# Attention groups: another order of the side work over the 48 units

### What is the reference?

```python
q = apply_rotary_emb(q, cos, sin)
k = apply_rotary_emb(k, cos, sin)
scores = jnp.einsum('bhid,bhjd->bhij', q, k, preferred_element_type=jnp.float32) * scale
scores = jnp.where(causal, scores, -jnp.inf)
probs = jax.nn.softmax(scores, axis=-1).astype(x.dtype)
out = jnp.einsum('bhij,bhjd->bhid', probs, v, preferred_element_type=jnp.float32).astype(x.dtype)
out = out.transpose(0, 2, 1, 3).reshape(batch, seq_len, NUM_HEADS * HEAD_DIM)
out = jnp.einsum('btd,od->bto', out, wo, preferred_element_type=jnp.float32)
```

### What was edited?

The side items get other steps in the groups from the second on (qk, v, tr and wo also in the first). The evenly spread maxima, formerly one formula from step 8 to 39, follow a list of 36 steps from 8 to 40; the join goes from step 40 to 41. The transposes of the output of the first two heads are at 33 and 46 instead of 32 and 36. The rotary sums on GpSimd follow one step after their products instead of two, the split of q and k five steps after instead of six. New switches for delays and for the subtraction ahead of the side items are there, but empty or off, so that they change nothing.

```diff
-ROPE_LAG = 6
-SUM_LAG = 2
-REST_LAG = 6
+ROPE_LAG = 5
+SUM_LAG = 1
+REST_LAG = 5
...
-QK_STEPS = (0, 2, 8, 11, 18, 18, 26, 28)
-V_STEPS = (4, 20, 26, 46)
-LN_STEPS = (23, 30)
-MX_FIRST, MX_LAST, JOIN_STEP, MT_STEP = 8, 39, 40, 43
-TR1_STEPS, WO_STEPS, TR0_STEPS = (11, 15), (19, 21), (32, 36)
+QK_STEPS = (1, 2, 7, 11, 16, 17, 23, 27)
+V_STEPS = (5, 24, 35, 46)
+LN_STEPS = (16, 32)
+MX_STEPS = (8, 8, 9, 10, 11, 12, 13, 14, 15, 15, 17, 18, 19, 19, 20, 20, 21, 21,
+            22, 23, 25, 25, 26, 28, 29, 29, 30, 31, 33, 34, 36, 36, 37, 38, 38, 40)
+JOIN_STEP, MT_STEP = 41, 43
+DVE_LAG = {}
+ACT_LAG = {}
+LOW_FIRST = False
+TR1_STEPS, WO_STEPS, TR0_STEPS = (10, 16), (17, 18), (33, 46)
...
-                        first, last = MX_SECOND if s == 0 else (MX_FIRST, MX_LAST)
                         i = h * len(MAXB) + k
-                        put(s, first + i * (last - first) // (GH * len(MAXB) - 1), ("mx", h, k))
+                        first, last = MX_SECOND
+                        put(s, MX_STEPS[i] if s > 0 else first + i * (last - first) // (GH * len(MAXB) - 1),
+                            ("mx", h, k))
...
+    def late(lags):
+
+        index = {key: i for i, key in enumerate(steps)}
+        to = {}
+        for key in steps:
+            for x in at.get(key, []):
+                lag = lags.get(x[1], 0) if key[0] >= 0 else 0
+                to.setdefault(steps[min(index[key] + lag, len(steps) - 1)], []).append(x)
+        return to
+
+    dve_at, act_at = late(DVE_LAG), late(ACT_LAG)
...
+                if LOW_FIRST and s >= 0 and U <= last_unit and not lo_on_pool(U % SU):
+                    low(U)
-                for item in at.get((s, u), []) if s <= LAST else []:
+                for item in dve_at.get((s, u), []) if s <= LAST else []:
                     side(item)
...
-                if s >= 0 and U <= last_unit and not lo_on_pool(U % SU):
+                if not LOW_FIRST and s >= 0 and U <= last_unit and not lo_on_pool(U % SU):
                     low(U)
```

More of the change, by code:

```diff
@@ L585, in _ @@
                     exps(U)
-                for item in at.get((s, u), []):
+                for item in act_at.get((s, u), []):
                     side(item)
@@ L798, in _ @@
                     out_scale(Uw, n)
-                for item in at.get((s, u), []) if s > LAST else []:
+                for item in dve_at.get((s, u), []) if s > LAST else []:
                     side(item)
```

### What did one profiled run look like?

How to read it: one execution, slowest core, us unless ns; L and a number is a source line. 1 busy time by engine, 2 the same in 40 slices (tenths; PEclk the granted TensorE clock), 3 DMA queues, 4 the chain that set the end, 5 groups by cost and what they waited for, 6 DMA issues and landing times. The chain is left out here.

```text
span 1259.3 us, 34888 instructions
## 1 busy us (share of the span) xinstructions
PE 1144.7 (91%) x13543; PEld 788.8 (63%) x13543; DVE 983.3 (78%) x2220; ACT 956.5 (76%) x2193; POOL 947.3 (75%) x984
## 2 busy tenths in 40 slices
PE   4689999999999999999999999999999598999996
PEld 1256676676767676767667676767777454566553
DVE  7798777787868797878778787979674559867987
ACT  3667888878787878787887879787979665766574
POOL 3578889889888989898988889898767475334463
PEclk8699999999999999999999999999999899999998
DMA  6652425243351515152515334251602100000011
GB/s 201 147 135 52 123 65 129 60 118 82 89 127 43 133 38 136 37 134 69 129 49 128 83 87 118 53 135 35 153 2 65 51 2 1 1 1 1 2 35 34
DMA packets 50660, 97.03 MB, mean 77 GB/s; under 512 B 6720, under 2 KB 23360, under 8 KB 48448
## 3 DMA queue, kind: packets, MB, share of 16 engines
q1 hardware_dynamic: 50496, 94.81, 30.2%
HBM read 58.47 MB, written 34.60 MB: 74 GB/s over the span
## 5 line engine op out<-in xcount | busy, mean ns | idle before, releaser
L807 POOL TENSOR_TENSOR Plo<-P,Phi 128x512 f16<-128x512 f32 (+3 forms) x640 | 538.3, 866 | 129.2 <-ACT P L498 128.6
L495 ACT ACTIVATE Phi<-psS 128x512 f16<-128x512 f32 (+3 forms) x768 | 384.0, 500 | 149.5 <-PE psS L353 105.9
L498 ACT ACTIVATE P<-psS 128x512 f32<-128x512 f32 (+3 forms) x640 | 307.0, 480 | 0.0
L347 PE MATMUL psS<-Q,K 128*128 128x512 f16 (+3 forms) x768 | 252.0, 328 | 40.5 <-DVE Plo L654 37.1
L374 PE MATMUL psO<-V,Plo 128*128 128x65 f16 x2304 | 288.7, 194 | 0.0
L370 PE MATMUL psO<-V,Phi 128*128 128x65 f16 x2304 | 287.5, 192 | 0.0
L372 PE MATMUL psO<-V,Phi 128*128 128x64 f16 x2304 | 286.6, 192 | 0.0
L703 DVE TENSOR_REDUCE pmax<-psX 128x1 f32<-128x512 f32 x384 | 252.9, 684 | 23.0 <-PE psX L434 14.3
L370 PEld LDWEIGHTS psO<-V,Phi 128*128 128x128 f16 x2304 | 219.5, 98 | 56.6 <-issue 0.4
L350 PE MATMUL psS<-Q,K 65*128 65x512 f16 (+3 forms) x768 | 252.2, 328 | 0.0
L434 PE MATMUL psX<-K,Q 128*128 128x512 f16 (+4 forms) x768 | 227.5, 332 | 11.7 <-DMA Q<-HL 3.8
(11 more groups left out here) (200 smaller groups left out, 2161.1 us busy)
## 6 DMA issues: line engine op xcount, KB each, us to landing
K<-k_way SPq DMA_DIRECT2D x48, 512.0 KB, 7.0
k_way<-HL SPq DMA_DIRECT2D x64, 256.0 KB, 3.7
q_way<-HL SPq DMA_DIRECT2D x60, 256.0 KB, 3.7
Q<-q_way SPq DMA_DIRECT2D x60, 256.0 KB, 7.1
Q<-q_way SPq DMA_DIRECT2D x15, 512.0 KB, 11.9
out<-y SPq DMA_DIRECT2D x8, 256.0 KB, 2.2
y<-in_x SPq DMA_DIRECT2D x3, 512.0 KB, 10.8
hn<-in_x SPq DMA_DIRECT2D x3, 512.0 KB, 5.5
```

The source lines that it names most:

```text
L347: nc.tensor.matmul(out, M.K1[:, p, h, j * P:(j + 1) * P], M.Q1[:, p, h, c:c + w], start=True, stop=False)
L495: nc.scalar.activation(M.Phi[:, U % NP_, 0:w], X, ACT.Exp, scale=SCALE)
L498: nc.scalar.activation(full, X, ACT.Exp, scale=SCALE).then_inc(S.exp_done, 1)
L807: nc.gpsimd.tensor_tensor(M.Plo[:, U % NP_, 0:w], M.P32[:, U % NP_, 0:w], M.Phi[:, U % NP_, 0:w], ALU.subtract).then_inc(S.lo_pool, 1)
```

### How fast was the old version?

| | |
|---|---|
| time before, median of 3 (range) | 1259.34 us (1259.14 to 1259.83) |
| time of the profiled execution | 1261.32 us |
| its span | 1259.3 us |
| TensorE busy | 1144.7 us (91%) |
| TensorE weight loads | 788.8 us (63%) |
| VectorE | 983.3 us (78%) |
| ScalarE | 956.5 us (76%) |
| GpSimd | 947.3 us (75%) |

### Did it help?

Change in run time: -4.0%.

| | before | after |
|---|---|---|
| time, median of 4 (range) | 1259.59 us (1259.14 to 1262.99) | 1210.25 us (1208.45 to 1211.64) |
| ratio, 95% interval | | 0.9602 [0.9581, 0.9623] |
| span of the profiled execution | 1259.3 us | 1209.6 us |
| spacing of the groups (last of the 15 joins less the first, by 14) | 57.99 us | 54.64 us |

The kernel is 49 us faster; 1248 us had been forecast, with 1236 as the lower bound. A group is 3.35 us shorter, which in 15 groups is 50 us: all of the gain is in the groups. A row of waits gives the us in total, the times and the longest.

The account below looks back on a forecast made before the run. TensorE was taken to bound the attention groups, leaving only its idle time to win: about 34 us of waits for VectorE's subtractions, a third saved, 1259.3 - 11 = 1248 us, range 1236 to 1261.

Parts of the forecast that it names:

- What bounds the kernel: Attention groups: TensorE sets the pace, busy 115.15 us of a steady 120, so only its idle, about 5 us, can be won.
- Who ends the idle time: First score matmuls wait 27.5 us in 700 for VectorE's subtractions of units 4 and 8 of each head, behind side items.
- The size of the pool: TensorE's idle before first score matmuls: 27.5 us in 700, about 34 us over some 860 us of groups.
- I expect a third to be saved: Of the 34 us of waits in the groups, 11 us saved, new waits of VectorE and the banks counted.
- steps 8, 28, 32 and 40: Subtractions there get less ahead on VectorE; at 8 the start may come up to 1.3 us earlier.
- Steps 28 and 32: Items ahead of the subtraction: four to one at 28; a maximum or the join leaves at 32 and 40.
- Steps 16 and 20: Subtractions there stay as loaded or get worse: a rotary item goes to 16, another maximum to 20; no separate size.
- The way to the other side: Crowded steps 16 to 18, three side banks: two 0.6 us waits in 15 groups, 18 us, giving 1266 us; slower 0.15.

### Why was the prediction wrong?

**What bounds the kernel: right.** The prediction said that TensorE sets the pace in the attention groups and that only its idle time can be won. After the change TensorE is busy 119.85 of 120 us, and the gain is in the groups alone (57.99 to 54.64 us each).

**Who ends the idle time: right, and it is the main cause.** It named VectorE's subtractions of units 4 and 8 of each head, done behind the side items of their step, whose score bank TensorE needs three units later. Counted from the start of one matmul to the start of the next, beyond what the first of the two needs, the lost time of TensorE in 14 groups fell by 48.4 us, as much as they became shorter. Of that, 34.6 us were lost before the first matmul of a unit's scores, which needs such a bank. The idle time of this matmul's weight load that ended with such a subtraction fell from 54.5 to 13.2 us in the whole kernel.

**The size of the pool: the first error.** The sum took the idle time in the matmul row, 27.5 us in 700, and made it 34 us of the groups; the profile itself has 37.1 us of it. A matmul's busy time covers a part of each wait: it shrank by 18.2 us with the work unchanged. Counted from start to start the first score matmuls lost 49.6 us in 14 groups before and 15.0 after.

**"I expect a third to be saved": the step that failed most.** Of the 49.6 us 70% went; a third of them would still have been only 17 us. There was no row behind the third. The prediction took the gain from steps 8, 28, 32 and 40. The subtractions of 8, 28 and 40 did bring 16 us in 14 groups (0.26, 0.54 and 0.35 us per group), not 11. It left out the subtraction of step 4, which waited behind the v item until that went to step 5: 0.93 us per group, the largest single wait, fell to 0. And it left out the one of step 44: 0.50 to 0.08 us. These two are 19 of the 48.4 us.

**Steps 28 and 32: the item directly ahead was not it.** At 28 three instructions stood ahead, not four (two rotary products and a maximum), and one after. Without the rotary item there, in the kernel before, the wait for that subtraction hardly changed (0.74 to 0.68 us per group at the weight load); with the item back in the new kernel (and three more moves) it was 0.16 us, but with the old even spread of the maxima it was 0.58. The subtraction of step 32 had no wait that could go.

**Steps 16 and 20 "stay as loaded or get worse": without effect.** No wait for these subtractions is seen in groups 3 to 14, neither before nor after. The v item that left step 20 for 24 was not counted either. The prediction counted what stands ahead of a subtraction on VectorE but not what TensorE has to do until it needs the bank. Step 44's subtraction, waited for at 47, is the clearest case: with only the late transpose of the new kernel put back to step 36 a wait of 0.61 us per group returned at 47, although VectorE's subtraction ended no later. The transposes at 46 fill the wait. That kernel took 1225.6 us instead of 1210.3; the rest of the 15.4 us goes with a second new wait, of 0.69 us per group, of the transposes at 36 for a side bank.

**The way to the other side, waits for side banks (psX) at 16 to 18: did not happen, and the sign was wrong.** The matmuls of the side items lost 1.59 us per group before and 0.63 after, 13.5 us less in 14 groups. The sum put nothing for this. With the 34.6 us at the first score matmuls it makes up the gain.

**What the change is worth by parts.** No part carries it, and the parts do not add. Into the kernel before, the four moves that clear the way at steps 4, 8, 28 and 40 bring 17.4 us; with the new lags of the rotary work and the late transpose as well, 19.3 us. Out of the new kernel, the same four cost 27.4 us, the list of the maxima 16.2, the transpose 15.4 and the lags 28.8, together 88 us of 49. Two reasons are shown. One: when one engine stops being late, the next one is. With 88 us less of VectorE work in the old order (maxima over half of the columns, which leaves out half of the scores) the kernel was only 12.3 us faster; the weight loads had 14.6 us of new waits for GpSimd, and those at 7, 11 and 47 stayed. Two: 22.2 of the 28.8 us of the lags are a blockage that neither kernel had to that extent: a tiny copy on VectorE that took 3.98 us in 4 of 15 groups of the new kernel with the old lags, until a row of GpSimd work ended; as a reduction it took 0.16 us and the kernel 1216.85 us instead of 1239.03. In the kernel before, the copy's median was 0.44 and its longest 1.47 us, so it is no large part of the measured gain.

**What stays open.** Some 30 us separate the new kernel from the old one with four moves, lags and transpose. They belong to the list of the maxima with the other places of the q, k, v and projection items, together; the waits left there (0.88 us per group at 11, 0.68 at 31, 0.41 at 43, 1.51 for side banks) are the same kind. The wait at 31 came back with the old spread of the maxima alone (0.58 us), and so did some of the side banks' (0.41 to 0.69); for the others no single move was tried.

### What carries over to other kernels?

When a pipelined TensorE is the limit, size its waits from the start of one matmul to the start of the next: here the idle time in the matmul row was too small a pool, and the idle time before weight loads too large (18.7 us of it for GpSimd went with 6.6 us of time). List every handoff of the loop before taking a share, as the largest one here was not on the list. A joint reordering can win most of the pool even where four of its moves win a third. For each handoff compare two things, what stands ahead of it on the helping engine and how much work the waiting engine has until it needs it; here a side item of TensorE moved into the gap took a wait away without a faster helper. Undoing one part of a tuned order can cost more than the part is worth, so a part's price holds only for the order in which it was measured.

### What did the runs show of the hardware?

A VectorE copy of 128x8 f32 within SBUF, and a tensor_tensor with both inputs there, took 3.98 us instead of 0.17 to 0.32 us in 9 of 30 groups, and ended each time 0.03 us after a back-to-back row of GpSimd subtractions; in other groups, with GpSimd as busy, they took 0.26 us. What decides between the two is open. In the kernel before, the copy took 0.44 to 0.45 us in nine of 15 groups and ended 0.03 us after a single GpSimd subtraction, with the next one already running. A tensor_reduce in the same place took 158 to 162 ns in all 15. The subtraction on VectorE itself, one input in PSUM, kept to 679 to 694 ns in the kernels before and after.

The standstill costs more than its 3.6 us of TensorE. In the 10 us that hold the end of such a one the granted clock was 0.83, against 1.00 around it (new kernel with the rotary sums and splits one step later, as in the kernel before; a row has the window, its length, the busy us and instructions of PE, PEld, DVE, ACT and POOL, the granted clock, DMA share and GB/s; 2.4 GHz is the upper level, and the mean is a mix with the lower, 1.2 GHz):

```profile
450.00:460.00 10.00, 9.07 (x135) 6.11 (x132) 8.32 (x16) 9.20 (x23) 10.00 (x12) 1.00 0.38 93
460.00:470.00 10.00, 7.02 (x93) 5.79 (x94) 5.22 (x8) 5.95 (x16) 4.52 (x6) 0.83 0.12 30
470.00:480.00 10.00, 9.73 (x130) 6.96 (x127) 7.80 (x14) 9.21 (x22) 9.62 (x10) 1.00 0.98 233
```

From the join's copy of this group to that of the next are 60.4 us (458.61 to 519.02), against 55.0 us between groups without a blockage (347.36 less 292.40 in the same trace): 5.4 us for a wait of 3.6.
